# A new order of one tile's work on all engines in a graph-attention and LSTM kernel

## The diff under test

On GpSimd the order within a main turn becomes: the power of tile n-1, its `x1` store, then the backward half of the output of tile n-2 and its store, then `finish_in`, then the forward half of the output of tile n-1, which waits for its new state and no longer for its gate. On VectorE `pick` comes behind `normalise`; `guard` of the fourth part, `spread_tops` and the transpose of quarter 2 come in another order, with `bounds` ahead of the merges of quarter 3; one merge of the next tile comes ahead of `new_cell` and one ahead of `new_state`. On ScalarE `x_turned`, `inputs`, `gate_values` and `cell_out` move by up to one half-quarter of exponentials. On TensorE `x_turned`, `x_product` and `h_product` come one group later, and `top_across` stands between the two halves of `x_product`. No operation is added or removed.

```diff
--- before.py
+++ after.py
@@ -470,14 +470,6 @@
             body(L - 2, 0, 1, "main", True)
             body(L - 1, 1, 0, "main", True)
 
-        def prepared(n, u, c):
-
-            return (n, u, c + 2, 0) if c < 2 else (n + 1, 1 - u, c - 2, 1)
-
-        def turned_at(n, u, c):
-
-            return (n, u, c + 1, 0) if c < 3 else (n + 1, 1 - u, 0, 1)
-
         def quarter(u, c):
             return raw[:, u, :, c * W:(c + 1) * W]
 
@@ -557,15 +549,17 @@
 
                     if not (isinstance(mm, int) and mm == 0):
                         pool.wait_ge(base_stored, at(mm, 16, 0))
-                    pool.wait_ge(picked, at(mm, 3, 6))
+                    pool.wait_ge(picked, at(mm, 3, 3))
+                    nc.gpsimd.tensor_tensor(w3[:, :], S2[:, u, :], fb[:, 0, :], ALU.mult).then_inc(part_a, 1)
+                    pool.wait_ge(h_ready, at(mm, 1, WARM + 1))
                     nc.gpsimd.tensor_tensor(base[:, :], x1[:, :], h2[:, :], ALU.add).then_inc(x1_added, 1)
-                    nc.gpsimd.tensor_tensor(w3[:, :], S2[:, u, :], fb[:, 0, :], ALU.mult).then_inc(part_a, 1)
                     pool.wait_ge(x1_added, at(mm, 1, 2))
                     hold(pool)
                     pool.wait_ge(part_a, at(mm, 3, 1))
                     nc.gpsimd.tensor_tensor(base[:, :], base[:, :], w3[:, :], ALU.add).then_inc(part_a, 1)
 
                 def backward_part(mm, u):
+                    pool.wait_ge(picked, at(mm, 3, 6))
                     pool.wait_ge(part_a, at(mm, 3, 2))
                     nc.gpsimd.tensor_tensor(w3[:, :], S2[:, 1 - u, :], fb[:, 1, :], ALU.mult).then_inc(part_a, 1)
                     pool.wait_ge(part_a, at(mm, 3, 3))
@@ -575,30 +569,31 @@
                     pool.wait_ge(base_ready, at(mm, 1, 2))
                     hold(pool)
                     pool.dma_start(base_dram[:, bass.ds(position, 1), :].rearrange("k o d -> k (o d)"), base[:, :]).then_inc(base_stored, 16)
-
-                def output(mm, u, position):
-                    forward_part(mm, u)
-                    backward_part(mm, u)
-                    store_base(mm, position)
 
                 def turn(n, u, more, prev, late):
                     if prev:
                         m = n - 1
                         mm = m - WARM if prev == "main" else None
                         position = m - WARM if prev == "main" else m + OFF
-                        if late:
-                            output(mm - 1, u, position - 1)
                         finish_rstd(m)
                         finish_x(m, position)
+                        if late:
+                            backward_part(mm - 1, u)
+                            store_base(mm - 1, position - 1)
                         finish_in(m, position)
+                        if mm is not None:
+                            forward_part(mm, 1 - u)
 
                 for _ in tiles(pool, turn):
                     pass
-                output(L - 2 - WARM, 0, OFF - 2)
                 finish_rstd(L - 1)
                 finish_x(L - 1, OFF - 1)
+                backward_part(L - 2 - WARM, 0)
+                store_base(L - 2 - WARM, OFF - 2)
                 finish_in(L - 1, OFF - 1)
-                output(L - 1 - WARM, 1, OFF - 1)
+                forward_part(L - 1 - WARM, 1)
+                backward_part(L - 1 - WARM, 1)
+                store_base(L - 1 - WARM, OFF - 1)
                 pool.wait_ge(base_stored, 16 * OFF)
                 pool.wait_ge(x1_stored, 16 * L)
                 pool.wait_ge(in_stored, 16 * L)
@@ -656,31 +651,40 @@
 
                 def turn(n, u, more, prev, late):
                     m = n - 1
-                    for c in range(QC):
-                        if prev and c == 1:
-                            x_turned(m)
-                        pn, pu, pc, ahead = prepared(n, u, c)
-                        if ahead <= more:
-                            exponentials(pn, pu, pc, 0)
-                        if prev and c == 0:
-                            elu(m)
-                        if prev and c == 3:
-                            cell_out(m)
-                        if ahead <= more:
-                            exponentials(pn, pu, pc, 1)
-                        if prev and c == 1:
-                            inputs(m)
-                        if prev and c == 2:
-                            gate_values(m)
-                        if c == 0 and more >= 1:
-                            mask(n + 1, 1 - u, 2)
-                            mask(n + 1, 1 - u, 3)
-                        if c == 3 and more >= 2:
-                            mask(n + 2, u, 0)
-                        if prev and c == 3:
-                            state_turned(m)
-                        if c == 3 and more >= 2:
-                            mask(n + 2, u, 1)
+
+                    exponentials(n, u, 2, 0)
+                    if prev:
+                        elu(m)
+                    exponentials(n, u, 2, 1)
+                    if more >= 1:
+                        mask(n + 1, 1 - u, 2)
+                        mask(n + 1, 1 - u, 3)
+
+                    exponentials(n, u, 3, 0)
+                    if prev:
+                        x_turned(m)
+                    exponentials(n, u, 3, 1)
+                    if more >= 1:
+                        exponentials(n + 1, 1 - u, 0, 0)
+                    if prev:
+                        inputs(m)
+
+                    if more >= 1:
+                        exponentials(n + 1, 1 - u, 0, 1)
+                        exponentials(n + 1, 1 - u, 1, 0)
+                    if prev:
+                        gate_values(m)
+
+                    if more >= 1:
+                        exponentials(n + 1, 1 - u, 1, 1)
+                    if prev:
+                        cell_out(m)
+                    if more >= 2:
+                        mask(n + 2, u, 0)
+                    if prev:
+                        state_turned(m)
+                    if more >= 2:
+                        mask(n + 2, u, 1)
 
                 for g in range(SETS):
                     mask(0, 0, g)
@@ -831,37 +835,46 @@
                 def turn(n, u, more, prev, late):
                     m = n - 1
                     mm = m - WARM if prev == "main" else None
-                    for c in range(QC):
-                        if prev and c == 0:
-                            divide(m, 1 - u)
-                        if prev and c == 3:
-                            new_cell(m)
-                        tn, tu, tc, ahead = turned_at(n, u, c)
-                        if ahead <= more:
-                            turn_blocks(tn, tu, tc)
-                        if prev and c == 0:
-                            if late:
-                                pick(mm - 1, u)
-                            normalise(m, mm)
-                        if prev and c == 3:
-                            new_state(m, mm)
-                        if c == 1 and more >= 1:
-                            guard(n + 1, 1 - u, 3)
-                            spread_tops(n + 1, 1 - u)
-                        pn, pu, pc, ahead = prepared(n, u, c)
-                        if ahead <= more:
-                            merge(pn, pu, pc, 0)
-                        if prev and c == 0:
-                            normalised(m)
-                        if ahead <= more:
-                            merge(pn, pu, pc, 1)
-                        if c == 0 and more >= 1:
-                            guard(n + 1, 1 - u, 2)
-                        if c == 1 and more >= 1:
-                            bounds(n + 1, 1 - u)
-                        if c == 3 and more >= 2:
-                            guard(n + 2, u, 0)
-                            guard(n + 2, u, 1)
+
+                    if prev:
+                        divide(m, 1 - u)
+                    turn_blocks(n, u, 1)
+                    if prev:
+                        normalise(m, mm)
+                    if late:
+                        pick(mm - 1, u)
+                    merge(n, u, 2, 0)
+                    if prev:
+                        normalised(m)
+                    merge(n, u, 2, 1)
+                    if more >= 1:
+                        guard(n + 1, 1 - u, 2)
+
+                    if more >= 1:
+                        guard(n + 1, 1 - u, 3)
+                        spread_tops(n + 1, 1 - u)
+                    turn_blocks(n, u, 2)
+                    if more >= 1:
+                        bounds(n + 1, 1 - u)
+                    merge(n, u, 3, 0)
+                    merge(n, u, 3, 1)
+
+                    turn_blocks(n, u, 3)
+                    if more >= 1:
+                        merge(n + 1, 1 - u, 0, 0)
+                        merge(n + 1, 1 - u, 0, 1)
+                        merge(n + 1, 1 - u, 1, 0)
+
+                    if prev:
+                        new_cell(m)
+                    if more >= 1:
+                        turn_blocks(n + 1, 1 - u, 0)
```

(36 more changed lines are left out.)

## What the kernel has to compute

```python
def gnn(h, adj, W, a):
    Wh = h @ W
    e = leaky_relu(Wh @ a[:256] + (Wh @ a[256:]).T, 0.2)
    e = where(adj > 0, e, -9e15)
    return elu(softmax(e, axis=1) @ Wh)

def ffn(x, ...):                       # LSTM with 256 units along the rows
    out = lstm(x, W_ih, W_hh, b_ih, b_hh)
    g = argmax(out @ W_lin.T + b_lin, axis=-1)      # 0 or 1
    w = g * out
    inc = cumsum(w, axis=1)
    return 2.0 * out + (inc - w) * fw_att + (inc[:, -1:] - inc) * bw_att

x = x + gnn(layernorm(x), adj, W, a)
x = x + ffn(layernorm(x)[None], ...)[0]
```

## The kernel as it stood

| | |
|---|---|
| median of 3 runs | 3068.59 us |
| lowest, highest | 3067.35, 3072.15 us |
| the profiled execution's own time | 3073.43 us |
| its span | 3071.8 us |
| TensorE busy | 2690.6 us, 88% |
| VectorE busy | 2381.2 us, 78% |
| ScalarE busy | 2108.1 us, 69% |
| GpSimd busy | 480.2 us, 16% |

### Profiler output for the unedited kernel

One profiled execution on the slowest core, in us unless ns is written; L12 is line 12 of the kernel. 1 busy time (PEld: TensorE's weight loads), 2 busy tenths in 40 slices (PEclk: granted clock), 3 DMA queues, 4 the chain that ended last, 5 costly groups with the idle time before them and its releaser, 6 DMA issues. The chain is left out here.

```text
span 3071.8 us, 40454 instructions
## 1 busy us (share of the span) xinstructions
PE 2690.6 (88%) x10960; PEld 2041.1 (66%) x11024; DVE 2381.2 (78%) x3395; ACT 2108.1 (69%) x3107; POOL 480.2 (16%) x634
## 2 busy tenths in 40 slices
PE   5579999999999999998898889888998889896993
PEld 3467777777777777776776667666766667674662
DVE  4688888888888888888787878888887878862444
ACT  2577888888888888887777777767776777751331
POOL 3300000000000000000111111111111110112552
PEclk9789999999999999999999999999999999998996
DMA  9235555555555555555554455445554455421334
GB/s 242 47 79 127 129 130 128 129 130 130 129 130 130 130 130 129 129 128 121 131 128 106 110 126 130 112 106 119 130 124 104 113 129 130 109 80 47 115 120 137
DMA packets 107491, 371.10 MB, mean 121 GB/s; under 512 B 24512, under 2 KB 58304, under 8 KB 74560
## 3 DMA queue, kind: packets, MB, share of 16 engines
q1 hardware_dynamic: 91392, 320.35, 45.8%
q0 software_dynamic: 13824, 46.15, 3.8%
q10 hardware_dynamic: 2240, 4.20, 0.5%
HBM read 315.76 MB, written 54.85 MB: 121 GB/s over the span
## 5 line engine op out<-in xcount | busy, mean ns | idle before, releaser
L896 PE MATMUL ps_o<-wh,turnd 128*128 128x257 f32 x8192 | 1908.3, 388 | 82.0 <-DVE turnd L753 72.4
L896 PEld LDWEIGHTS ps_o<-wh,turnd 128*128 128x128 f32 x8192 | 1564.2, 194 | 383.2 <-DVE turnd L753 94.2
L622 ACT ACTIVATE ex<-raw,small 128x512 f32<-128x512 f32 x1024 | 678.2, 710 | 200.1 <-DVE small L739 199.5
L746 DVE TENSOR_TENSOR raw<-ex,raw 128x1024 f32<-128x1024 f32 x512 | 624.4, 1240 | 117.0 <-ACT raw L626 117.0
L626 ACT ACTIVATE raw<-raw,small 128x512 f32<-128x512 f32 x1024 | 676.1, 708 | 0.0
L716 DVE CUSTOM_DVE_ANT_0 raw<-t_sb,raw 128x2048 f32<-128x2048 f32 x256 | 583.2, 2279 | 100.6 <-ACT raw L612 100.6
L753 DVE STREAM_TRANSPOSE turnd<-raw 128x2048 f32<-128x2048 f32 x256 | 590.3, 2306 | 50.9 <-PE ps_o L896 50.8
L612 ACT ACTIVATE raw<-raw,small 128x2048 f32<-128x2048 f32 x256 | 503.6, 1992 | 64.0 <-DMA raw<-adj 47.9
L918 PE MATMUL ps_g<-wih,xnT 128*128 128x512 f32 x512 | 251.8, 615 | 7.5 <-issue 4.4
L926 PE MATMUL ps_g<-whh,hT 128*128 128x512 f32 x512 | 230.2, 592 | 1.2 <-ACT xp L643 1.2
L546 POOL TENSOR_TENSOR small<-small 128x1 f32<-128x1 f32 x64 | 67.3, 1052 | 970.6 <-DVE small L795 969.9
(11 more groups left out here) (174 smaller groups left out, 1926.8 us busy)
## 6 DMA issues: line engine op xcount, KB each, us to landing
raw<-adj SPq DMA_DIRECT2D x1024, 256.0 KB, 9.5
xp_dram<-xp POOLq DMA_DIRECT2D x64, 512.0 KB, 2.9
raw<-xp_dram SPq DMA_DIRECT2D x32, 512.0 KB, 3.5
wh<-x SPq DMA_DIRECT2D x32, 256.0 KB, 11.2
x_in<-x SPq DMA_DIRECT2D x64, 128.0 KB, 3.0
x_dram<-x POOLq DMA_DIRECT2D x64, 128.0 KB, 2.0
out<-wh SPq DMA_DIRECT2D x8, 1024.0 KB, 7.8
base_dram<-base POOLq DMA_DIRECT2D x32, 128.0 KB, 2.0
```

Of the source, the lines that this page charges most:

```text
L622: nc.scalar.activation(ex[:, h, g % 2, :], raw[:, u, g, c * W:(c + 1) * W], ACT.Exp, bias=BOUND1[u][:, g:g + 1], scale=1.0)
L746: v.tensor_tensor(both, ex[:, h, :, :], both, ALU.max).then_inc(merged, 1)
L896: last = nc.tensor.matmul(ps_o[u][:, 0:D + 1], turnd[:, c % 2, b * P:(b + 1) * P], wh[:, c * BQ + b, 0:D + 1], start=c == 0 and b == 0, st ...
```

## Forecast, written ahead of the run

The prediction took TensorE to bound both main and warm turns. Savings of 115 us in the main turns and 25 us in the warm ones, together 140 us, took 3068.6 to about 2930 us, range 2890 to 2990 us.

## Measured

Change in run time: +1.3%.

The changed kernel takes 3109.34 us (median of 4 runs, 3105.14 to 3109.53), the kernel before 3068.53 us beside it. The ratio is 1.0128 with a 95% interval of 1.011 to 1.0145: slower by 1.3%.

What follows compares the result with a forecast made beforehand.

Steps and rivals of the forecast that it cites:

- TensorE bounds both kinds of turn: Main and warm turns: TensorE sets the time, so its waits are what can be won; 140 us in all.
- TensorE's 4.5 us wait for the normalised tile xn goes, worth 3.7 us in each main turn: Main turns: power right behind the variance readies xn in time; 4.5 us less 0.8 for VectorE, times 31, 115 us.
- The earlier bounds win 25 us in the warm turns: Warm turns: earlier bounds let ScalarE, then the guards, run ahead, halving TensorE's 1.6 us transpose wait; 0.8 us times 32.
- The rival: VectorE's new order stops TensorE over 5 us each main turn, 1 us each warm; near 3110 us; chance of slower 0.04.

## Looking back

### Why the prediction was wrong

The prediction gave 2930 us, with 0.93 for faster; the changed kernel measured 3109.34 us against 3068.53, 1.3% slower.

**The main cause.** The change moves ScalarE's copy of the input product behind the next tile's first exponentials. GpSimd's 512 KB store of that copy then starts 0.5 us after the adjacency load of the tile two ahead, where it used to start ahead of it (5.5 us in a warm tile, 4.2 us in a main one) and land after 2.9 us. The load's second part is masked 14.6 us after the issue instead of 12.4 us in a warm tile and 12.7 us in a main one. That mask stands in a closed loop (last transpose of a tile, load, mask, guard, `divide`, the rest of VectorE's order, last transpose of the next tile), so each tile takes that much longer. Three numbers show it. With the copy alone put back the changed kernel took 2981.4 us, 128 us less. With nothing but the store held back until that part had landed it took 2992.8 us. And the kernel before, with nothing changed but a store held until the load's start, went from 3069.8 to 3170.3 us.

**"TensorE bounds both kinds of turn": this is the step that failed.** From it the sum had terms for TensorE's waits alone and put the moved copy and its store at nothing; they cost 128 us. TensorE was 95% busy in the warm turns and its waits were short, but they were waits for VectorE. The pitch was the length of the loop over load, mask and VectorE. In a main tile of the changed kernel 14.6 us of load, 4.4 us of mask and guard, 22.9 us of VectorE's order and 0.2 us to the next issue make 42.1 us, against a pitch of 41.9 us in the mean of five tiles, with no wait for TensorE in it. In the warm turns of the kernel before, the pitch was 38.3 us with 12.4 us of load; with only the store held until the load's start it was 40.1 us with 14.3 us of load, and the rest stayed at 25.9 us. A wait of the busiest engine showed where it stood still, not what the pitch was made of.

**TensorE's 4.5 us wait for the normalised tile xn goes, worth 3.7 us in each main turn: right in mechanism, the term too large.** The wait did go (125 us in the kernel before, none after), for the reason given: the power no longer stands behind the output work. But what it was worth had to be read on VectorE, which stood 2.5 us for the power and 0.6 us for GpSimd's sum. With only GpSimd's new order and the later pick the kernel took 2990.6 us, 79 us less, 2.6 us a main turn against 3.7 forecast. GpSimd's output work now runs beside some of the guards and the normalised tile, which grew in the mean from 2279 to 2491 ns and from 413 to 819 ns.

**The earlier bounds win 25 us in the warm turns: wrong in sign.** The warm turns lost 76 us, 72 of them by the copy's place (they ended at 1516.3 us, and at 1444.5 us with the copy put back). TensorE's wait for row transposes there, 1.6 us a tile, grew up to 3.5 us, since the guard ahead of `divide` waited for the load. Without the collision it was not cured either: with the copy put back the wait was 45.4 us in 1000 us against 42.5 us before, and the warm turns ended 4.6 us later than before. So the 25 us were not there to win. The prediction priced moves on GpSimd, VectorE and TensorE but did not follow ScalarE's copy to the DMA that it releases.

**The rival.** The strongest way to slower was given as near 3110 us, by VectorE's new order starving TensorE for over 5 us in every main turn. The number fits by chance only. The main turns were 40 us faster, not slower. With the copy back all the rest of the order stood as changed, and the kernel took 2981.4 us, 9 us less than with GpSimd's new order and the later pick alone. So the other moves cost nothing in sum (about 5 us more in the warm turns, 16 us less in the main ones); they were not tried one by one.

**The sum as measured.** GpSimd's new order and the later pick 79.3 us less, the other moves but the copy 9.1 us less, the copy's place 127.9 us more: 3069.8 - 79.3 - 9.1 + 127.9 = 3109.3 us. These are differences between neighbouring kernels, so the sum closes by itself: it shares the time out and tests nothing. Without the copy's part it still ends 51 us above the 2930 us forecast: the main turns were 96 us shorter where 115 were expected, and the warm turns 5 us longer where 25 were to be won.

**What a page adds.** The Trainium skill, "DMA: Bandwidth & Descriptors", section "Issuing engines are not separate DMA queues", says that DMAs issued by ScalarE, SyncE or GpSimd end on the same 16 DMA engines and interleave. The trace agrees: the store, from GpSimd's queue, lands after 7.3 us instead of 2.9 us, and the load, from SyncE's, has its second part masked 2.2 us later in a warm tile. By that statement a store on another queue was no protection, and the changed place of one copy was worth following to its DMA.

### What to carry to other kernels

Before pricing a wait, close the loop: start at a recurring event (here the load's issue), follow what it releases until the same event comes again, and see that the pieces sum to the pitch; only pieces of that loop pay. When a change moves the producer of a DMA, look at which other transfer the new start falls on, above all a load that a buffer's release has just started. A large transfer that nobody awaits soon belongs ahead of the load that the loop awaits, or behind its first parts; here the first way gave 2981.4 us and the second 2992.8 us.

### What was not expected of the hardware

**VectorE beside GpSimd.**
```profile
300.00:1300.00 1000.00, 952.07 (x3962) 724.43 (x3961) 864.96 (x1145) 806.50 (x1120) 68.00 (x78) 1.00 0.56 130
1450.00:2650.00 1200.00, 1096.93 (x4617) 837.07 (x4616) 1077.47 (x1385) 918.26 (x1274) 267.49 (x263) 1.00 0.53 126
```

Its longest waits there are 1.9 and 2.1 us. The matrix product's record falls from 395 to 382 ns with the clock at 1.00 in the main turns, 128 x 13 ns = 1.7 us a tile. VectorE's wait for a transpose buffer that TensorE frees fell with it, from 33.8 to 9.8 us in these 1200 us. How much of the 79 us came by the clock and not by GpSimd's order was not tried apart.
